# Layer 1 of a four-layer graph network: the row factor of the attention moved from the exponentials to the sum with X1

## The chip, the cores and the metric

The kernel runs on one core of one Trainium2 chip. The metric is the device time of one execution in microseconds (us), lower is better. TensorE is called PE in the profile (PEld is its loading of weights), VectorE is DVE, ScalarE is ACT, GpSimd is POOL and SyncE is SP.

## What is computed

The input is 128 graphs of 128 nodes with 256 features, and a 128x128 adjacency matrix for each. Four attention layers follow each other. Layer 0 and layer 2 have 8 heads, layer 1 and layer 3 have one. The change touches layer 1 alone:

```
# layer 1
q = x @ Wq + bq ;  k = x @ Wk + bk
scores = (q @ k^T) / sqrt(256)
mask   = adj == 0
attn   = softmax(where(mask, -1e18, scores))
attn   = where(mask, 0, attn)
x2     = layer_norm(x + (attn @ x) @ Wc) * gamma + beta
```

The second `where` matters for a row that has no neighbour at all: the softmax would spread it evenly, and the mask makes it zero.

## The kernel before

**Tiling.** Two graphs (G = 2) are worked on together, so there are 64 pairs. A tile holds 128 nodes in the partitions and the two graphs side by side, for example X1 as 128 x 2 x 256 in fp32. Most products are made from fp32 operands cut into two parts (hi and lo), three matmuls for one.

**Order.** The work is software pipelined by hand. Each engine has one function `turn(t)` in which its instructions stand in a fixed order. In turn i an `if t.has(n)` block works on pair i - n: block -1 prepares layer 0 of the next pair, 0 ends layer 0, 1 does layer 1 and the head of layer 2, 2 does layer 2 and the head of layer 3, 3 ends layer 3. So one turn carries parts of five pairs, and every engine executes its list in order. 68 turns are run, 59 of them in a hardware loop. Semaphores order the engines among each other: `t.wait_ge(s, t.now(n))` waits for this turn's work on s, `t.was(n)` for that of the turn before, mostly so that a buffer may be written again.

**Layer 1 on VectorE before** (function `turn` of the vector block): L1162 makes a bias of -1e30 where the adjacency is zero, L1178 adds the row terms to it, L1203 makes MASK1 (1 or 0) from the same adjacency. L966 adds the bias to the scores, negates them into E1 and leaves the minimum in NM1. ACT then makes the exponentials in place in E1 and their row sums SUM1 (L769). L985 takes the reciprocal RS1, and L988 makes A1 = E1 * RS1 * MASK1, one instruction for each graph. PE transposes A1 (L562), ACT copies it to A1T (L788), and PE multiplies it with X1 (L608). DVE cuts the result into CT1 hi and lo (L1040, L1048), PE multiplies with Wc (L378), and L1067 adds X1: Y[1] = PSUM + X1. Behind it come the statistics (L1077, L1082), POOL's 1/sqrt (L1256, L1258), the scaling by DVE (L1101), and POOL's gamma and beta, which give X2 (L1266, L1270).

**Around it.** In the same part of the turn POOL writes X1 of the next pair (L1263), DVE writes OUT (L1093), the row terms U1 (L1109) and X3 (L1117), and PE transposes X3, X1 and X2 (L436), in this order. Earlier in the turn DVE makes KT (L949), for which PE waits at the values of layer 2 (L469).

Of the kernel before, what the change touches and what calls it, by code (L numbers as in the profile page):

```python
# [23 lines left out]
P = 128  # L24
D = 256
C = D // P
G = 2
# [3 lines left out]
SLOTS = 8  # L31
LN_EPS = 1e-5
MASKED = -1.0e30
HUGE = 3.0e38

ALU = mybir.AluOpType
# [8 lines left out]
def build(nc, x, adj, w, out):  # L45
# [6 lines left out]
    with ExitStack() as ctx:  # L52
        def sb(name, *shape, dt=F32):
            return ctx.enter_context(nc.sbuf_tensor(name, [P, *shape], dt))
# [4 lines left out]
        def sems(*names):  # L59
            return [sem(n) for n in names]  # L60
# [7 lines left out]
        class Joined:  # L68
# [7 lines left out]
        work = ctx.enter_context(nc.psum_tensor("work", [P, 4, 512], F32))  # L76
# [8 lines left out]
        ident = sb("ident", P)  # L85
# [25 lines left out]
        X1, X2, X3 = sb("X1", G, D), sb("X2", G, D), sb("X3", G, D)  # L111
# [18 lines left out]
        Y = {l: sb(f"Y{l}", G, D) for l in (0, 1)}  # L130
# [2 lines left out]
        VE = {l: sb(f"VE{l}", G) for l in (0, 1)}  # L133
        RSTD = {l: sb(f"RSTD{l}", G) for l in (0, 1)}
        G1 = sb("G1", C, G * P)
        MASK1, BIAS1 = sb("MASK1", G * P), sb("BIAS1", G * P)
        U1, U1junk = sb("U1", G), sb("U1junk", G, D)
        E1, A1, A1T = sb("E1", G * P), sb("A1", G * P), sb("A1T", G * P)
        NM1, SUM1, RS1 = sb("NM1", G), sb("SUM1", G), sb("RS1", G)
        CT1 = Split("CT1", C, G * P)  # L140
        AC2 = sb("AC2", G, 2)
        F3 = sb("F3", G, D)
# [24 lines left out]
        x_in, adj_in, out_stored = sems("x_in", "adj_in", "out_stored")  # L167
# [11 lines left out]
        g1_ps, s1_ps, a1t_ps, ct1_ps = sems("g1_ps", "s1_ps", "a1t_ps", "ct1_ps")  # L179
# [8 lines left out]
        ot0_hi, ot2_sb, bias0_sb, lnadj2_sb, exp1, exp3, a1t_sb, e3t_sb, ct1_hi = sems(  # L188
            "ot0_hi", "ot2_sb", "bias0_sb", "lnadj2_sb", "exp1", "exp3", "a1t_sb", "e3t_sb", "ct1_hi")
# [8 lines left out]
        rs_sb = {0: sems("rs0a", "rs0b"), 2: sems("rs2a", "rs2b")}  # L198
        v2_sb = sems("v2a_sb", "v2b_sb")
        f3_sb = sems("f3a_sb", "f3b_sb")  # L200
        mask1_sb, nbias1_sb, bias1_sb, t1_all, rs1_sb, a1_sb = sems(
            "mask1_sb", "nbias1_sb", "bias1_sb", "t1_all", "rs1_sb", "a1_sb")
        bias2_sb, ot0_lo, ct1_lo, u3_sb, l3_sb, nm3_sb, rs3_sb, out_sb = sems(
            "bias2_sb", "ot0_lo", "ct1_lo", "u3_sb", "l3_sb", "nm3_sb", "rs3_sb", "out_sb")
        y_sb, stat_sb, mv_sb, z_sb = ({l: sem(f"{n}{l}") for l in (0, 1)} for n in ("y_sb", "stat_sb", "mv_sb", "z_sb"))
# [26 lines left out]
        def by_graph(bank):  # L232

            return work[:, bank].rearrange("p (g d) -> p g d", g=G)
# [77 lines left out]
        @block.sync  # L312
        def _(sp):
            sp.dma_start(X0[:], x_dram[:, 0]).then_inc(x_in, 16)
            sp.dma_start(adjs[:, 0, :].rearrange("p (g k) -> p g k", g=G), adj_dram[:, 0]).then_inc(adj_in, 16)
            for n in ("Wq0", "Wv0", "fc3", "Wk1", "Wq2", "Wv2"):
                sp.dma_start(stage[n], w[n].rearrange("(c p) d -> p c d", p=P)).then_inc(w_in[n], 16)

            sp.wait_ge(dve_const, 1)

            def spread(l):

                for r in range(R):
                    q = slice(r * HD, (r + 1) * HD)
                    sp.dma_start(KD.both[q, :, :, r * P:(r + 1) * P].bitcast(F32).rearrange("p s n k -> p (s n) k"),
                                 KT.both[q].bitcast(F32).rearrange("p s c (g k) -> p (s c g) k", g=G)
                                 ).then_inc(keys_spread[l], 16)

            def turn(t):
                if t.has(-1):  # L330
                    t.apart()
                    t.wait_ge(k_lo[0], t.now(-1))
                    t.wait_ge(s_ps[2][1], t.was(1))
                    t.first_and_last("KD", 0)
                    spread(0)
                if t.has(1):
                    t.apart()
                    t.wait_ge(k_lo[2], t.now(1))
                    t.wait_ge(s_ps[0][1], t.now(-1))
                    t.first_and_last("KD", 1)  # L340
                    spread(2)
                if t.has(-2):
                    t.apart()
                    t.wait_ge(xt_ps[0], t.was(-2))
                    t.wait_ge(x0b_sb, t.was(-2))

                    t.wait_ge(x_in, t.was(-2), 16)
                    v = t.i + 2
                    x_src = x_dram[:, v] if t.fixed else x_dram[:, bass.ds(v, 1)].rearrange("t u g d -> t (u g) d")
                    sp.dma_start(X0[:], x_src).then_inc(x_in, 16)  # L350
                    t.apart()
                    t.wait_ge(adj_in, t.was(-2), 16)

                    t.wait_ge(lnadj2_sb, t.was(0))
                    t.wait_ge(m3_sb, t.was(1))
                    t.wait_ge(mask1_sb, t.was(0))
                    t.wait_ge(nbias1_sb, t.was(0))
                    a_src = adj_dram[:, v] if t.fixed else adj_dram[:, bass.ds(v, 1)].rearrange("q u g k -> q (u g) k")
                    sp.dma_start(t.slot(-2).rearrange("p (g k) -> p g k", g=G), a_src).then_inc(adj_in, 16)
                if t.has(3):  # L360
                    t.apart()
                    t.wait_ge(out_sb, t.now(3))
                    v = t.i - 3
                    dst = out_dram[:, v] if t.fixed else out_dram[:, bass.ds(v, 1)].rearrange("t u g d -> t (u g) d")
                    sp.dma_start(dst, OUT[:]).then_inc(out_stored, 16)


            run(sp, turn, multiples=((2, 16),))
            sp.wait_ge(out_stored, 16 * NP_)


        @block.tensor
        def _(pe):
# [99 lines left out]
            def turn(t):  # L473
# [81 lines left out]
                    values(0, 0, 1)  # L555
                if t.has(1):

                    t.wait_ge(a1_sb, t.now(1))
                    t.wait_ge(bias2_sb, t.now(2))
                    t.first_and_last(2, 4)  # L560
                    for g in range(G):
                        mm = nc.tensor.transpose(work[:, 2, g * P:(g + 1) * P], A1[:, g * P:(g + 1) * P], ident[:])  # L562
                    mm.then_inc(a1t_ps, 1)
                if t.has(-1):

# [134 lines left out]
        def _(act):  # L700
# [62 lines left out]
            def turn(t):  # L763
                if t.has(1):

                    t.wait_ge(t1_all, t.now(1))
                    t.wait_ge(a1_sb, t.was(1))
                    for g in range(G):
                        ins = nc.scalar.activation(E1[:, g * P:(g + 1) * P], E1[:, g * P:(g + 1) * P], ACT.Exp,  # L769
                                                   scale=-1.0, bias=NM1[:, g:g + 1], accum_out=SUM1[:, g:g + 1])  # L770
                    ins.then_inc(exp1, 1)
# [124 lines left out]
        def _(dve):  # L896
# [61 lines left out]
            def turn(t):  # L958
                if t.has(1):

                    t.apart()
                    t.wait_ge(s1_ps, t.now(1))
                    t.wait_ge(bias1_sb, t.now(1))
                    t.wait_ge(a1_sb, t.was(1))
                    for g in range(G):
                        ins = nc.vector.tensor_tensor_reduce(  # L966
                            out=E1[:, g * P:(g + 1) * P], in0=work[:, 1, g * P:(g + 1) * P],
                            in1=BIAS1[:, g * P:(g + 1) * P], scale=-1.0, scalar=HUGE, op0=ALU.add, op1=ALU.min,
                            accum_out=NM1[:, g:g + 1])
                    ins.then_inc(t1_all, 1)  # L970
# [9 lines left out]
                if t.has(1):  # L980

                    t.wait_ge(exp1, t.now(1))
                    t.wait_ge(mask1_sb, t.now(1))
                    t.wait_ge(a1t_ps, t.was(1))
                    nc.vector.reciprocal(RS1[:], SUM1[:]).then_inc(rs1_sb, 1)  # L985
                    t.wait_ge(rs1_sb, t.now(1))
                    for g in range(G):
                        ins = nc.vector.scalar_tensor_tensor(  # L988
                            out=A1[:, g * P:(g + 1) * P], in0=E1[:, g * P:(g + 1) * P], scalar=RS1[:, g:g + 1],
                            in1=MASK1[:, g * P:(g + 1) * P], op0=ALU.mult, op1=ALU.mult)  # L990
                    ins.then_inc(a1_sb, 1)
                if t.has(2):

                    t.apart()
# [68 lines left out]
                if t.has(1):  # L1063

                    t.wait_ge(y_ps[1], t.now(1))
                    t.wait_ge(x2_sb, t.was(1))
                    nc.vector.tensor_tensor(Y[1][:], by_graph(3), X1[:], ALU.add).then_inc(y_sb[1], 1)  # L1067
                if t.has(3):
                    t.wait_ge(exp3, t.now(3))
                    t.wait_ge(out_sb, t.was(3))  # L1070
# [125 lines left out]
                if t.has(-1):  # L1196
                    t.wait_ge(exp_all[0][1], t.now(-1))
                    inverse(0, 1)
                if t.has(0):

                    t.wait_ge(adj_in, t.now(0), 16)
                    t.wait_ge(a1_sb, t.was(0))
                    nc.vector.tensor_scalar(MASK1[:], t.slot(0), 0.0, None, ALU.not_equal).then_inc(mask1_sb, 1)  # L1203
                if t.has(1):

                    t.wait_ge(c2_ps, t.now(1))
# [128 lines left out]
```

## Time and profile before

| | us |
|---|---|
| device time, median of 3 runs | 2342.62 |
| lowest and highest of the runs | 2340.49, 2343.13 |
| span of the profiled execution, first to last instruction | 2340.9 |

The span is that of one execution under the profiler, the runs were timed without it; the median is 1.7 us longer than the span. A busy time in the page counts an instruction from its start to its end, and instructions of one engine overlap a little at their ends, so the distance from one start to the next is shorter than the duration. In a timeline a row such as "x2" merges two neighbouring instructions, and a bracket gives the time in which the engine had stood idle before it, with the releaser. The mean granted TensorE clock of the span is 0.983 of full speed.

### The profile page before, as it was taken

How to read it: one execution, taken by the hardware profiler on the slowest of the kernel's cores; microseconds unless marked ns; L12 is line 12 of the kernel's file. 1: busy time of each engine (PE TensorE's matmuls, PEld its weight loads, DVE VectorE, ACT ScalarE, POOL GpSimd, SP SyncE). 2: the span in 40 equal slices, each digit the busy share in tenths (PEclk: the TensorE clock that was granted, in tenths of full speed). 3: DMA queues.
4: the chain of work that ended last, by engine and by line, in shares of the span. 5: the costliest groups of instructions: out<-in, count | busy, mean ns of one | idle time of the engine just before them, and what ended most of it. 6: DMA issues, size and time to landing. Idle time of an engine off the chain costs nothing. (4 is left out here: it accounts for less than half of the span.)

```text
span 2340.9 us, 61318 instructions
## 1 busy us (share of the span) xinstructions
PE 2143.2 (92%) x18497; PEld 1884.7 (81%) x18497; DVE 2091.3 (89%) x8532; ACT 1707.3 (73%) x6165; POOL 1109.5 (47%) x914
## 2 busy tenths in 40 slices
PE   4699999999999999999999999999999999999986
PEld 3588888888888888888888888888888888888874
DVE  2599999999999999999999999999999999999973
ACT  2477777778778778777777877877877777777762
POOL 1344544544544554454454454454445445445431
PEclk8899999999999999999999999999999999999987
DMA  3122122122212212212212221221221221222210
GB/s 90 25 46 56 38 58 49 44 52 49 54 42 49 58 38 50 57 38 58 50 41 56 49 49 48 49 58 38 49 58 38 54 54 38 58 49 46 51 28 23
DMA packets 195041, 113.50 MB, mean 48 GB/s; under 512 B 11686, under 2 KB 194748, under 8 KB 195004
## 3 DMA queue, kind: packets, MB, share of 16 engines
q1 hardware_dynamic: 193120, 110.67, 20.1%
q0 software_dynamic: 480, 1.05, 0.3%
q10 hardware_dynamic: 1404, 1.32, 0.2%
q8 instruction: 19, 0.31, 0.1%
q14 instruction: 18, 0.15, 0.0%
HBM read 29.11 MB, written 16.78 MB: 20 GB/s over the span
## 5 line engine op out<-in xcount | busy, mean ns | idle before, releaser
L1243 POOL TENSOR_TENSOR E<-E,RS 128x1024 f32<-128x1024 f32 x256 | 488.1, 1907 | 773.3 <-DVE RS L944 767.4
L752 ACT ACTIVATE E<-E,NM 128x128 f32<-128x128 f32 x2048 | 791.1, 392 | 10.0 <-DVE NM L935 10.0
L935 DVE CUSTOM_DVE_ANT_0 E<-score_ps,BIAS 128x128 f32<-128x128 f32 x2048 | 451.1, 284 | 33.4 <-PE score_ps L378 33.2
L752 ACT ACTIVATION_READ_ACCUMULATOR E<-E,NM 128x1 f32 x2048 | 392.6, 192 | 0.0
L378 PE MATMUL score_ps<-KD,QT_hi 128*128 128x512 f32 x1024 | 346.2, 419 | 14.8 <-issue 7.1
L461 PE MATMUL score_ps<-ident,E 128*128 128x128 f32 x2048 | 275.8, 279 | 17.2 <-POOL E L1243 17.1
L469 PE MATMUL work<-ET,V 128*32 128x128 f32 x4096 | 166.4, 280 | 99.0 <-DVE KT L949 81.3
L461 PEld LDWEIGHTS score_ps<-ident,E 128*128 128x128 f32 x2048 | 229.1, 143 | 32.4 <-POOL E L1243 19.4
L469 PEld LDWEIGHTS work<-ET,V 128*32 128x32 f32 x4096 | 98.8, 109 | 170.3 <-issue 126.2
L378 PEld LDWEIGHTS score_ps<-KD,QT_hi 128*128 128x128 f32 x1024 | 174.6, 190 | 56.3 <-issue 25.5
L841 ACT ACTIVATE XT_hi<-work 128x512 fp32r<-128x512 f32 x64 | 38.2, 597 | 227.1 <-PE work L436 227.1
L378 PE MATMUL score_ps<-KD,QT_lo 128*128 128x512 f32 x512 | 202.7, 396 | 0.0
L436 PE MATMUL work<-ident,X 128*128 128x128 f32 x1024 | 164.6, 285 | 26.6 <-DVE X L1117 11.9
L436 PEld LDWEIGHTS work<-ident,X 128*128 128x128 f32 x1024 | 112.7, 143 | 81.8 <-DVE X L1117 39.7
L935 DVE DVE_READ_ACCUMULATOR2_ANT NM<- 128x1 f32 x2048 | 166.7, 81 | 0.0
L835 ACT ACTIVATE ET<-score_ps 128x1024 f32<-128x1024 f32 x64 | 65.6, 1025 | 136.4 <-PE score_ps L461 136.4
L1273 POOL TENSOR_TENSOR XT_lo<-X1T,XT_hi 128x512 fp32r<-128x512 f32 x64 | 83.0, 1298 | 165.9 <-DVE XT_hi L1140 165.9
L1057 DVE TENSOR_SCALAR Y<-Y,MV,RSTD 128x256 f32<-128x256 f32 x128 | 149.6, 1209 | 4.1 <-POOL RSTD L1296 4.1
L378 PE MATMUL work<-wv_hi,XT_hi 128*128 128x258 f32 (+1 forms) x512 | 150.2, 293 | 1.1 <-DVE Y L1067 1.1
L378 PE MATMUL work<-XT_hi,wq_hi 128*128 128x256 f32 x512 | 148.5, 290 | 1.8 <-DVE XT_lo L1002 1.6
L378 PE MATMUL work<-XT_hi,wk_hi 128*128 128x256 f32 x512 | 150.0, 293 | 0.1
L378 PE MATMUL work<-XT_lo,wk_hi 128*128 128x256 f32 x512 | 144.3, 282 | 0.0
(199 smaller groups left out, 6949.3 us busy)
## 6 DMA issues: line engine op xcount, KB each, us to landing
KD<-KT SPq DMA_DIRECT2D x512, 128.0 KB, 2.8
X<-in_x SPq DMA_DIRECT2D x64, 256.0 KB, 2.8
out<-OUT SPq DMA_DIRECT2D x64, 256.0 KB, 2.6
adjs<-in_adj SPq DMA_DIRECT2D x64, 128.0 KB, 2.6
ET<-in_Wk ACTq DMA_DIRECT2D x2, 256.0 KB, 11.2
ET<-in_Wq SPq DMA_DIRECT2D x2, 256.0 KB, 13.6
ET<-in_Wv SPq DMA_DIRECT2D x2, 256.0 KB, 14.7
ET<-in_Wo ACTq DMA_DIRECT2D x1, 256.0 KB, 5.1
```

The costliest lines, as they stand in the source:

```text
L378: mm = nc.tensor.matmul(o, a, b, start=(n == 0), stop=(n == len(terms) - 1))
L436: mm = nc.tensor.transpose(work[:, bank, c * G * P + g * P:c * G * P + (g + 1) * P], x_[:, g, c * P:(c + 1) * P], ident[:])
L461: mm = nc.tensor.transpose(score_ps[:, 2 * g + h // R, (h % R) * P:(h % R + 1) * P], E[l][:, g, h, :], ident[:])
L469: mm = nc.tensor.matmul(work[r * HD:(r + 1) * HD, bank, m * G * P + g * P:m * G * P + (g + 1) * P], V[l][:, g, h * HD:(h + 1) * HD], ET[l] ...
L752: ins = nc.scalar.activation(E[l][:, g, h, :], E[l][:, g, h, :], ACT.Exp, scale=-1.0, bias=NM[l][:, j:j + 1], accum_out=SUM[l][:, j:j + 1])
L835: nc.scalar.activation(turned(2, 1), score_ps[:, 2:4], ACT.Copy).then_inc(et_sb[2][1], 1)
L841: nc.scalar.activation(XT[3].hi[:], by_chunk(0), ACT.Copy).then_inc(xt_hi[3], 1)
L935: ins = nc.vector.tensor_tensor_reduce(out=E[l][:, g, h, :], in0=score_ps[:, g * C + m, r * P:(r + 1) * P], in1=bias[:, g * P:(g + 1) * P] ...
L1057: ins = nc.vector.tensor_scalar(Y[0][:, g, :], Y[0][:, g, :], MV[0][:, g, 0:1], RSTD[0][:, g:g + 1], ALU.subtract, ALU.mult)
L1243: nc.gpsimd.tensor_tensor(E[l][:, g], E[l][:, g], RS[l][:, g * H:(g + 1) * H].unsqueeze(2).to_broadcast([P, H, P]), ALU.mult).then_inc(pro ...
L1273: nc.gpsimd.tensor_tensor(XT[1].lo[:], X1T[:], XT[1].hi[:].bitcast(F32), ALU.subtract).then_inc(xt_lo[1], 1)
```

## The change

The product of the exponentials with the row factor and the mask (A1, MASK1) goes. PE transposes E1 itself. The reciprocal of the sum goes to a new tile INV1. RS1 becomes that reciprocal times a test that is 1 where the row has a neighbour (NM1 under 1e29) and 0 where it has none; this is one instruction on 128x2. Masked entries of a row with neighbours have an exponential of zero anyway. The factor is applied after the product with Wc: the one addition on 128x512 at L1067 becomes two scalar_tensor_tensor on 128x256, PSUM * RS1 + X1. Waits that named `a1_sb` or `mask1_sb` now name `exp1`, `rs1_sb` or `a1t_ps`, or are dropped.

```diff
-        MASK1, BIAS1 = sb("MASK1", G * P), sb("BIAS1", G * P)
+        BIAS1 = sb("BIAS1", G * P)
...
@@ SP, load of the adjacency
-                    t.wait_ge(mask1_sb, t.was(0))
@@ PE, transposition
-                    t.wait_ge(a1_sb, t.now(1))
+                    t.wait_ge(exp1, t.now(1))
                     t.wait_ge(bias2_sb, t.now(2))
...
-                        mm = nc.tensor.transpose(work[:, 2, g * P:(g + 1) * P], A1[:, g * P:(g + 1) * P], ident[:])
+                        mm = nc.tensor.transpose(work[:, 2, g * P:(g + 1) * P], E1[:, g * P:(g + 1) * P], ident[:])
@@ ACT, exponentials
-                    t.wait_ge(a1_sb, t.was(1))
+                    t.wait_ge(rs1_sb, t.was(1))
@@ DVE, scores into E1
-                    t.wait_ge(a1_sb, t.was(1))
+                    t.wait_ge(rs1_sb, t.was(1))
+                    t.wait_ge(a1t_ps, t.was(1))
@@ DVE, after the exponentials
                     t.wait_ge(exp1, t.now(1))
-                    t.wait_ge(mask1_sb, t.now(1))
-                    t.wait_ge(a1t_ps, t.was(1))
-                    nc.vector.reciprocal(RS1[:], SUM1[:]).then_inc(rs1_sb, 1)
-                    t.wait_ge(rs1_sb, t.now(1))
-                    for g in range(G):
-                        ins = nc.vector.scalar_tensor_tensor(
-                            out=A1[:, g * P:(g + 1) * P], in0=E1[:, g * P:(g + 1) * P], scalar=RS1[:, g:g + 1],
-                            in1=MASK1[:, g * P:(g + 1) * P], op0=ALU.mult, op1=ALU.mult)
-                    ins.then_inc(a1_sb, 1)
+                    nc.vector.reciprocal(INV1[:], SUM1[:]).then_inc(inv1_sb, 1)
+                    t.wait_ge(inv1_sb, t.now(1))
+                    t.wait_ge(y_sb[1], t.was(1))
+                    nc.vector.scalar_tensor_tensor(out=RS1[:], in0=NM1[:], scalar=ALL_MASKED, in1=INV1[:], op0=ALU.is_lt,
+                                                   op1=ALU.mult).then_inc(rs1_sb, 1)
@@ DVE, sum with X1
-                    nc.vector.tensor_tensor(Y[1][:], by_graph(3), X1[:], ALU.add).then_inc(y_sb[1], 1)
+                    t.wait_ge(rs1_sb, t.now(1))
+                    for g in range(G):
+                        ins = nc.vector.scalar_tensor_tensor(out=Y[1][:, g, :], in0=work[:, 3, g * D:(g + 1) * D],
+                                                             scalar=RS1[:, g:g + 1], in1=X1[:, g, :],
+                                                             op0=ALU.mult, op1=ALU.add)
+                    ins.then_inc(y_sb[1], 1)
@@ DVE, the mask
-                if t.has(0):
-
-                    t.wait_ge(adj_in, t.now(0), 16)
-                    t.wait_ge(a1_sb, t.was(0))
-                    nc.vector.tensor_scalar(MASK1[:], t.slot(0), 0.0, None, ALU.not_equal).then_inc(mask1_sb, 1)
```

## Rows read from the trace of the kernel before

**Rows 1.** The page: busy time, share of the span and instructions by engine.

```profile
PE 2143.2 (92%) x18497; PEld 1884.7 (81%) x18497; DVE 2091.3 (89%) x8532; ACT 1707.3 (73%) x6165; POOL 1109.5 (47%) x914
```

**Rows 2.** One turn in three windows: length, busy PE, PEld, DVE, ACT, POOL, clock.

```profile
1185.77:1206.96 21.19, 21.19 (x184) 19.39 (x185) 19.48 (x99) 19.75 (x80) 7.59 (x5) 1.00 0.23 56
1206.96:1211.88 4.92, 3.72 (x33) 3.52 (x32) 4.88 (x9) 4.46 (x15) 4.47 (x5) 1.00 0.00 0
1211.88:1220.29 8.41, 7.84 (x74) 5.98 (x74) 8.12 (x27) 2.29 (x4) 5.29 (x6) 1.00 0.31 62
```

**Rows 3.** Waits, whole span: engine, waiting line, releaser: us, times, longest.

```profile
PE work L469 <- DVE KT L949: 81.3, 61, 1.5
...
PEld work L562 <- DVE A L988: 14.7, 63, 1.0
...
PE work L436 <- DVE X L1117: 11.9, 50, 2.2
```

**Rows 4.** Groups by line and shape: count, busy us, mean ns, idle before.

```profile
L1093 DVE SCALAR_TENSOR_TENSOR OUT<-work,RS,X 128x256 f32<-128x256 f32 x128 | 56.1, 480 | 22.0 <-PE work L643 22.0
...
L1067 DVE TENSOR_TENSOR Y<-work,X 128x512 f32<-128x512 f32 x64 | 43.2, 674 | 4.0 <-PE work L378 4.0
L988 DVE SCALAR_TENSOR_TENSOR A<-E,RS,MASK 128x128 f32<-128x128 f32 x128 | 39.3, 348 | 2.2
...
L1157 DVE TENSOR_TENSOR V<-work,bv 128x256 f32<-128x256 f32 x64 | 26.5, 415 | 0.0
...
L1203 DVE TENSOR_SCALAR MASK<-adjs 128x256 f32 x58 | 13.8, 237 | 0.0
```

**Rows 5.** Timeline of DVE, same turn: start, length, instruction, idle before it.

```profile
1211.68 0.67 DVE L1067 TENSOR_TENSOR Y<-work,X 128x512 f32<-128x512 f32 x1
1212.27 0.15 DVE L1071 RECIPROCAL RS<-SUM 128x2 f32<-128x2 f32 x1
...
1214.47 0.88 DVE L1093 SCALAR_TENSOR_TENSOR OUT<-work,RS,X 128x256 f32<-128x256 f32 x2 [0.16 <-PE work L643]
1215.26 1.18 DVE L1101 TENSOR_SCALAR Y<-Y,MV,RSTD 128x256 f32<-128x256 f32 x2
1216.36 0.41 DVE L1109 CUSTOM_DVE_ANT_0 U1junk<-X,wu 128x256 f32<-128x256 f32 x1
...
1216.71 1.49 DVE L1109 CUSTOM_DVE_ANT_0 U1junk<-X,wu 128x256 f32<-128x256 f32 x1
...
1218.13 0.68 DVE L1117 TENSOR_TENSOR X<-work,X 128x512 f32<-128x512 f32 x1
```

**Rows 6.** Timeline of POOL in the same stretch.

```profile
1213.71 0.22 POOL L1256 TENSOR_SCALAR VE<-MV 128x2 f32<-128x2 f32 x1 [1.40 <-issue]
...
1214.68 1.28 POOL L1263 TENSOR_TENSOR X<-Y,beta 128x512 f32<-128x512 f32 x1
1216.52 1.40 POOL L1266 TENSOR_TENSOR Y<-Y,gamma 128x512 f32<-128x512 f32 x1 [0.55 <-DVE Y L1101]
1218.95 1.28 POOL L1270 TENSOR_TENSOR X<-Y,beta 128x512 f32<-128x512 f32 x1 [1.04 <-DVE X L1117]
```

**Rows 7.** Timeline of PE around the transposition of A1.

```profile
1199.40 0.65 PE L469 MATMUL work<-ET,V 128*32 128x128 f32 x16
1199.98 0.44 PE L562 MATMUL work<-ident,A 128*128 128x128 f32 x2
...
1200.79 0.65 PE L469 MATMUL work<-ET,V 128*32 128x128 f32 x16
1201.36 0.50 PE L378 MATMUL score_ps<-KD,QT_hi 128*128 128x512 f32 x1
```

**Rows 8.** Timeline of DVE: its waits around the removed instructions.

```profile
1195.33 0.35 DVE L1209 SCALAR_TENSOR_TENSOR BIAS<-work,AC,LNADJ 128x128 f32<-128x128 f32 x1 [0.34 <-PE work L521]
...
1199.11 0.17 DVE L985 RECIPROCAL RS<-SUM 128x2 f32<-128x2 f32 x1 [0.16 <-ACT E L769]
...
1203.17 0.29 DVE L935 CUSTOM_DVE_ANT_0 E<-score_ps,BIAS 128x128 f32<-128x128 f32 x1 [0.34 <-PE score_ps L378]
```

More of the change, by code:

```diff
@@ L33 @@
 MASKED = -1.0e30
+ALL_MASKED = 1.0e29
 HUGE = 3.0e38
@@ L135, in build @@
         G1 = sb("G1", C, G * P)
-        MASK1, BIAS1 = sb("MASK1", G * P), sb("BIAS1", G * P)
+        BIAS1 = sb("BIAS1", G * P)
         U1, U1junk = sb("U1", G), sb("U1junk", G, D)
-        E1, A1, A1T = sb("E1", G * P), sb("A1", G * P), sb("A1T", G * P)
-        NM1, SUM1, RS1 = sb("NM1", G), sb("SUM1", G), sb("RS1", G)
+        E1, A1T = sb("E1", G * P), sb("A1T", G * P)
+        NM1, SUM1, INV1, RS1 = sb("NM1", G), sb("SUM1", G), sb("INV1", G), sb("RS1", G)
         CT1 = Split("CT1", C, G * P)
@@ L200, in build @@
         f3_sb = sems("f3a_sb", "f3b_sb")
-        mask1_sb, nbias1_sb, bias1_sb, t1_all, rs1_sb, a1_sb = sems(
-            "mask1_sb", "nbias1_sb", "bias1_sb", "t1_all", "rs1_sb", "a1_sb")
+        nbias1_sb, bias1_sb, t1_all, inv1_sb, rs1_sb = sems(
+            "nbias1_sb", "bias1_sb", "t1_all", "inv1_sb", "rs1_sb")
         bias2_sb, ot0_lo, ct1_lo, u3_sb, l3_sb, nm3_sb, rs3_sb, out_sb = sems(
```

## Prediction

> **What bounds the kernel now.** The page comes first: PE is busy 92% and VectorE (DVE) 89% of the span [rows 1]. With two engines so near to full, an average doesn't tell which of them a saving must reach; one turn has to be cut open. I took the turn from 1185.77 to 1220.29, 34.52 us, in the steady part, and cut it where PE's work changes hands [rows 2].
>
> In the first 21.19 us PE is busy 21.19 us. Nobody is waited for; PE alone sets this stretch. It runs from the transposition of X2 to the product with A1T (L608).
>
> In the next 4.92 us PE is busy 3.72 us and DVE 4.88 us. DVE takes the product over, cuts it into CT1, and goes on to KT (L949), for which PE waits at L469. That wait is the largest of PE in the list of waits, 81.3 us in 61 turns [rows 3].
>
> In the last 8.41 us PE is busy 7.84 us and DVE 8.12 us. DVE goes from KT to X3 (L1117), PE waits for X3 at its transposition L436 [rows 3], and POOL makes X2 from 1218.95, released by X3, until 1220.23 [rows 6]; PE then transposes X2, which is where the window ends. So the turn is a closed loop: 21.19 us of PE, 4.92 us of DVE behind PE's L608, 8.41 us of DVE and POOL behind KT. Only what lies in one of these three pieces, on the engine that sets it, moves the time. A saving on DVE in the first piece meets a PE that is full.
>
> **The parts of the change.** First what goes. MASK1 (L1203) is 237 ns, and A1 (L988) is 39.3 us over 64 pairs [rows 4], 0.61 us a turn. Both are in the first piece. Behind MASK1 DVE stands 0.34 us until PE's L521 [rows 8]: without MASK1 it stands some 0.24 us longer and starts at the same time. MASK1 is worth nothing, and its cover is that wait: if PE came 0.34 us earlier it would be worth 0.24 us. Behind A1 come the scores of layer 2's first graph, which may now start up to 0.45 us earlier (0.61 less about 0.15 for the new small instruction, whose size is that of the 128x2 reciprocal at 0.15 us [rows 5]). But already now DVE waits 0.34 us before the second graph for PE's scores [rows 8], so the lead ends there, still inside the PE piece. The small instruction costs nothing for the same reason; were that cover gone, it would cost between 0 and 0.15 us a turn, up to 9.6 us in all.
>
> Then the wait of PE on A1, which the change brings forward. The list of waits puts 14.7 us in 63 turns on the weight load of L562 [rows 3], 0.23 us a turn. I read it as no cost. In the timeline L562 starts 0.58 us after the start of the 16 small matmuls of L469 (1199.40 to 1199.98), and where nothing is waited for, the second L469 of the same turn is followed after 0.57 us (1200.79 to 1201.36) [rows 7]. PE doesn't get to the next group any sooner, so the wait hides in its own pace. E1 is there early enough: the reciprocal, released by the exponentials, starts at 1199.11 [rows 8], and PE comes at 1199.98. Bounds: 0.01 us (the difference of the two distances) and 0.23 us a turn; I take 0.01, the row of the same engine with the same work ahead, and count it as nothing.
>
> Now what is added on the path. L1067 stands behind KT, in the third piece. It becomes two instructions on 128x256 with a scalar by row, of the very shape and operands of OUT (L1093: PSUM, RS, an X tile). From start to next start L1067 takes 0.59 us (1211.68 to 1212.27) and the pair of L1093 0.79 us (1214.47 to 1215.26) [rows 5]; as busy time 43.2 against 56.1 us over 64 pairs [rows 4], which is the same 0.20 us a turn. Bounds: if a half cost only the 415 ns of the plain 128x256 addition L1157 and overlapped as L1093's halves do (2 x 480 less 877 = 83 ns), the pair would take 0.75 us, 0.07 more than the 0.675 us of before; if the halves did not overlap, 0.96 us, 0.29 more. I take 0.20, the row with the same operands.
>
> The Trainium skill, VectorE: DVE Perf Modes, section The TRN2 errata, gives (N+151)/0.96 ns for an fp32 tensor_tensor: 691 ns for 512 columns and 424 ns for 256, so a pair costs 0.157 us more and 64 pairs 10.1 us, by which the time would be 2352.7. The trace has 674 and 480 ns for the two forms, and the trace is used.
>
> Do these 0.20 us reach the end of the piece? The DVE list alone would say no: OUT waits 0.16 us for PE anyway [rows 5]. But a second path goes through POOL. The sum is followed by the statistics, and these release VE at 1213.71, behind it the 1/sqrt, and X of the next pair from 1214.68 to 1215.96 [rows 6]. DVE's two L1101 started at 1215.26 and ended only at 1216.44, 0.48 us after that X [rows 5]. L1101 releases POOL's Y*gamma, 1216.52 to 1217.92, and DVE's second L1109, which took 1.49 us where the first took 0.41, ended 0.28 us behind it; X3 follows at once, at 1218.13 [rows 5, 6]. So DVE's instructions there end when POOL's do, and each step of POOL hangs on the sum. The 0.16 us before OUT is no slack of this chain; all of it moves by 0.20 us, X3 too, and PE, which already waits for X3, waits 0.20 us longer. X2 and its transposition move with it, and the full PE piece behind can't make it up.
>
> The remaining edits cost nothing. The wait of L966 for a1t_ps is for the turn before, some 34 us old; so is that for y_sb[1]. The added wait at the sum is on an instruction of DVE itself 12 us earlier. SP loses a wait of an adjacency load; eight slots are in use and no row here shows PE or DVE waiting for that load. ACT waits for rs1_sb of the turn before in place of a1_sb.
>
> **Sum.** On DVE's books the change saves: 15 (L1203 on 64) + 39.3 - 12.9 (the sum) - 9.6 (the small one) = 32 us of busy time. On the path it costs 64 x 0.20 = 12.8 us. The profiled execution has 2340.9 us, the median of the runs is 1.7 us more; 2340.9 + 12.8 + 1.7 = 2355.4, and with a turn or two at the ends where other things bind, 2355.
>
> **The rivals.**
> One: the wait on A1 is real. If PE's issue after L469 does come sooner once the semaphore is up, 14.7 us come back in the PE piece against 12.8 lost: 2340.7. For it speaks the list of waits, against it the 0.57 and 0.58 us. It decides if L562 follows L469 after less than 0.57 us.
> Two: the added 0.20 us is absorbed before X3, as the DVE list alone suggests (0.16 us before OUT). That gives 2342.6 plus at most 64 x 0.04 = 2.6 us, about 2344. Against it speaks the chain through POOL.
> Three, faster: the 0.45 us that DVE gains ahead of layer 2's scores reaches PE, because something that PE uses at the end of the first piece hangs on DVE and not on PE. 64 x 0.45 = 28.8 less 12.8 gives 2326.6. It decides if DVE no longer waits 0.34 us before the second graph's scores; against it stands PE's 21.19 of 21.19 us. The Trainium skill, Perfetto Trace Analysis, section Identifying the Most-Contended Engine, says to take occupancy for VectorE, weight-load share for TensorE, and to optimize the highest first. That would be DVE here (89% against 81%) [rows 1]. As a mechanism of this kernel it is rival four, which stands on rows alone: the turn follows DVE's busy time, and the 32 us saved come off in full, 2342.6 less 32 is 2310.6. It decides if DVE is busy to the end in every window; in the first it is busy 19.48 of 21.19 us [rows 2].
> That the change would not do what it says has little room: the instructions that go are named, and nothing else makes A1 or MASK1.
>
> **How the numbers follow.** Forecast (2347 to 2361 by the bounds 0.07 and 0.29): 0.74. Rival one 0.09, rival two 0.08, rival three 0.06, rival four 0.03. A measurement of this kernel can tell about 0.2%, 4.7 us, from no change. Slower 0.74, same 0.17, faster 0.09. The forecast alone holds under 8 in 10, so the range goes down to take in rivals one and two: 2340 to 2360; the forecast's own is 2347 to 2360.
>
> **What would show it.** After: the pair at the sum near 0.88 us busy, 0.79 from start to start; VE, X, Y*gamma, L1117 each about 0.20 us later behind KT; PE's wait before L436 for X3, 11.9 us in 50 turns [rows 3], up by about 0.20 us a turn; L562 still 0.57 to 0.58 us behind L469; DVE waiting longer before L1209 and the layer-2 scores; a turn of 34.7 us where it was 34.52. The prediction is wrong if X3 doesn't move against KT, or if the 21.19 us of PE get shorter.

## The result, and the profile after

The changed kernel takes 2353.22 us (median of 4 runs, 2350.99 to 2354.59) against 2341.55 us of the kernel before in the same measurement (median of 4). The ratio is 1.0055, with a 95% interval of 1.0041 to 1.0069: half a per cent slower. The profiled execution has a span of 2349.2 us.

One turn of the changed kernel in the same three windows as [rows 2] (length, busy PE, PEld, DVE, ACT, POOL, clock, and at the end the share and the GB/s of the DMA engines):

```profile
1190.85:1212.03 21.18, 21.18 (x184) 19.43 (x185) 19.07 (x97) 19.73 (x80) 7.55 (x5) 1.00 0.22 56
1212.03:1217.08 5.05, 3.72 (x33) 3.53 (x32) 4.81 (x9) 4.47 (x15) 4.42 (x5) 1.00 0.00 0
1217.08:1225.67 8.59, 7.85 (x75) 5.98 (x75) 8.46 (x28) 2.29 (x4) 5.28 (x6) 1.00 0.30 61
```

The PE piece is 21.18 us where it was 21.19: the removals lie there and give nothing. The last piece, behind KT, has grown from 8.41 to 8.59 us with no more work for PE in it. The middle piece is 0.13 us longer in this turn, but the turn of [rows 2] was one of the short ones of its kernel (34.52 us, the mean is 34.63); the last section comes to that.

The end of the last piece is X3. VectorE's timeline of the turn, to be laid beside [rows 5]; the sum is now L1066, OUT L1095, the scaling L1103, U1 L1111, X3 L1119:

```profile
1216.87 0.86 DVE L1066 SCALAR_TENSOR_TENSOR Y<-work,RS,X 128x256 f32<-128x256 f32 x2
1217.66 0.15 DVE L1073 RECIPROCAL RS<-SUM 128x2 f32<-128x2 f32 x1
...
1219.67 0.88 DVE L1095 SCALAR_TENSOR_TENSOR OUT<-work,RS,X 128x256 f32<-128x256 f32 x2
1220.46 1.36 DVE L1103 TENSOR_SCALAR Y<-Y,MV,RSTD 128x256 f32<-128x256 f32 x2
1221.74 0.41 DVE L1111 CUSTOM_DVE_ANT_0 U1junk<-X,wu 128x256 f32<-128x256 f32 x1
...
1222.08 1.50 DVE L1111 CUSTOM_DVE_ANT_0 U1junk<-X,wu 128x256 f32<-128x256 f32 x1
...
1223.51 0.68 DVE L1119 TENSOR_TENSOR X<-work,X 128x512 f32<-128x512 f32 x1
```

And POOL's, beside [rows 6]:

```profile
1219.09 0.22 POOL L1253 TENSOR_SCALAR VE<-MV 128x2 f32<-128x2 f32 x1 [1.58 <-issue]
...
1220.06 1.28 POOL L1260 TENSOR_TENSOR X<-Y,beta 128x512 f32<-128x512 f32 x1
1221.90 1.40 POOL L1263 TENSOR_TENSOR Y<-Y,gamma 128x512 f32<-128x512 f32 x1 [0.55 <-DVE Y L1103]
1224.34 1.27 POOL L1267 TENSOR_TENSOR X<-Y,beta 128x512 f32<-128x512 f32 x1 [1.04 <-DVE X L1119]
```

Count from the start of the sum. Before it was at 1211.68, after at 1216.87. The next instruction follows after 0.79 us (0.59 before). VE on POOL starts 2.22 us behind the sum (2.03), POOL's X 3.19 (3.00), POOL's Y*gamma 5.03 (4.84), X3 6.64 (6.45). Each step is 0.19 to 0.20 us later. OUT no longer waits for PE, so its start moved by only 0.01 us (2.80 against 2.79), and yet X3 moved by 0.19: the delay went through POOL, and L1103 took 1.36 us where it had taken 1.18.

The waits of the whole span, beside [rows 3] (engine, line, releaser: us, times, longest):

```profile
PE work L469 <- DVE KT L949: 82.2, 61, 1.5
...
DVE BIAS L1206 <- PE work L521: 34.2, 64, 1.5
...
PE work L436 <- DVE X L1119: 25.4, 62, 3.1
...
DVE XT_lo L999 <- ACT XT_hi L792: 20.2, 64, 6.5
...
PEld work L562 <- issue: 12.3, 62, 0.2
```

Two of these as they were before:

```profile
DVE BIAS L1209 <- PE work L521: 24.0, 63, 1.5
...
DVE XT_lo L1002 <- ACT XT_hi L792: 11.0, 6, 6.6
```

PE waits 25.4 us for X3, 13.5 more than before; that is the whole loss, within the runs' spread. VectorE waits longer for PE's L521 in the place where the mask was, and where A1 was it now waits in every turn for ACT's XT_hi (L792), a little further down its list. The idle time ahead of L562 is still there, 12.3 us where it was 14.7, though the exponentials are done by then. Its releaser is now "issue": PE waits for nothing that the profile shows.

### The profile page after: what moved, and what is told of

Read it like the earlier page. It is cut to its first block and busy times, and to the rows that moved or that the text cites. A ratio compares the mean times of both kernels' runs of the same rounds, so it can differ in the third digit from the quotient of the medians.

```text
span 2349.2 us, 61137 instructions
## 1 busy us (share of the span) xinstructions
PE 2139.3 (91%) x18497; PEld 1882.8 (80%) x18497; DVE 2078.5 (88%) x8468; ACT 1706.1 (73%) x6165; POOL 1110.8 (47%) x914
## 5 line engine op out<-in xcount | busy, mean ns | idle before, releaser
L378 PE MATMUL score_ps<-KD,QT_hi 128*128 128x512 f32 x1024 | 345.8, 419 | 14.7 <-issue 6.8
L469 PE MATMUL work<-ET,V 128*32 128x128 f32 x4096 | 166.2, 280 | 99.8 <-DVE KT L949 82.2
L469 PEld LDWEIGHTS work<-ET,V 128*32 128x32 f32 x4096 | 98.7, 109 | 170.8 <-issue 126.7
L436 PE MATMUL work<-ident,X 128*128 128x128 f32 x1024 | 164.8, 285 | 38.4 <-DVE X L1119 25.4
L436 PEld LDWEIGHTS work<-ident,X 128*128 128x128 f32 x1024 | 112.9, 143 | 93.3 <-DVE X L1119 51.7
L1054 DVE TENSOR_SCALAR Y<-Y,MV,RSTD 128x256 f32<-128x256 f32 x128 | 144.1, 1165 | 12.4 <-POOL RSTD L1293 12.3
## 6 DMA issues: line engine op xcount, KB each, us to landing
ET<-in_Wq SPq DMA_DIRECT2D x2, 256.0 KB, 12.3
```

What stands on the lines that cost most here:

```text
L378: mm = nc.tensor.matmul(o, a, b, start=(n == 0), stop=(n == len(terms) - 1))
L436: mm = nc.tensor.transpose(work[:, bank, c * G * P + g * P:c * G * P + (g + 1) * P], x_[:, g, c * P:(c + 1) * P], ident[:])
L469: mm = nc.tensor.matmul(work[r * HD:(r + 1) * HD, bank, m * G * P + g * P:m * G * P + (g + 1) * P], V[l][:, g, h * HD:(h + 1) * HD], ET[l] ...
L1054: ins = nc.vector.tensor_scalar(Y[0][:, g, :], Y[0][:, g, :], MV[0][:, g, 0:1], RSTD[0][:, g:g + 1], ALU.subtract, ALU.mult)
```

## The experiments

The distances below are means over 54 steady turns, from starts in the timeline: the turn (X3 to X3), from CT1 hi (L1040 before) to the sum, from the sum to X3, and from X3 to the next CT1 hi. In e3 the sum is counted from the extra instruction ahead of it. The kernels e5 to e9 are explained further down.

| kernel | ratio to before, 95% | turn us | CT1 hi to sum | sum to X3 | X3 to CT1 hi |
|---|---|---|---|---|---|
| before | 1 | 34.63 | 4.78 | 6.45 | 23.39 |
| the change | 1.0055 [1.0041, 1.0069] | 34.82 | 4.80 | 6.65 | 23.38 |
| e1, sum only | 1.0064 [1.0050, 1.0077] | 34.90 | 4.81 | 6.65 | 23.44 |
| e2, removals only | 1.0005 [0.9995, 1.0014] | 34.57 | 4.72 | 6.46 | 23.38 |
| e3, extra ahead of the statistics | 1.0093 [1.0078, 1.0108] | 34.87 | 4.68 | 6.79 | 23.40 |
| e4, extra behind the statistics | 1.0006 [0.9996, 1.0015] | 34.53 | 4.68 | 6.46 | 23.39 |
| e5, KT ahead of the scaling | 0.9831 [0.9815, 0.9848] | 33.90 | 4.03 | 6.47 | 23.40 |
| e6, U1 moved | 0.9923 [0.9907, 0.9940] | 34.27 | 4.69 | 5.70 | 23.88 |
| e7, both orders | 0.9607 [0.9591, 0.9623] | 33.04 | 4.03 | 5.05 | 23.95 |
| e8, both orders with the change | 0.9642 [0.9626, 0.9658] | 33.20 | 4.02 | 5.08 | 24.11 |
| e9, factor ahead of the transposition | 0.9604 [0.9591, 0.9617] | 33.09 | 4.02 | 5.08 | 23.99 |

**The two halves of the change, each alone.** e1 is the kernel before with the sum in two instructions:

```diff
-                    nc.vector.tensor_tensor(Y[1][:], by_graph(3), X1[:], ALU.add).then_inc(y_sb[1], 1)
+                    for g in range(G):
+                        ins = nc.vector.scalar_tensor_tensor(out=Y[1][:, g, :], in0=work[:, 3, g * D:(g + 1) * D],
+                                                             scalar=ONE[:, g:g + 1], in1=X1[:, g, :],
+                                                             op0=ALU.mult, op1=ALU.add)
+                    ins.then_inc(y_sb[1], 1)
```

> The kernel before, with only the sum with X1 changed: two scalar_tensor_tensor on 128x256 with a scalar of one, in place of one addition on 128x512; A1 and MASK1 stay. Theory (the longer sum sits on the path from KT through POOL to X3, the removals are worth nothing): 64 x 0.19 = 12 us slower than before, the same as the change, Y to X3 6.65 us where it was 6.45. Rival (the removals gave something back inside the change, as 14.7 us for PE's wait on A1 would): this kernel is then slower than the change by that much, 2360 to 2368 us.

Measured: 2349.93 us against 2335.74, 1.0064, which is 14.2 us; sum to X3 6.65 us. The half that adds costs as much as the whole change, within the two intervals.

e2 is the changed kernel with that edit undone:

```diff
-                    t.wait_ge(rs1_sb, t.now(1))
-                    for g in range(G):
-                        ins = nc.vector.scalar_tensor_tensor(out=Y[1][:, g, :], in0=work[:, 3, g * D:(g + 1) * D],
-                                                             scalar=RS1[:, g:g + 1], in1=X1[:, g, :],
-                                                             op0=ALU.mult, op1=ALU.add)
-                    ins.then_inc(y_sb[1], 1)
+                    nc.vector.tensor_tensor(Y[1][:], by_graph(3), X1[:], ALU.add).then_inc(y_sb[1], 1)
```

> The change without its sum: A1 and MASK1 are gone, the factor is computed but not applied, the sum is the one addition on 128x512 of before. What it leaves out: the row factor. Theory: the time of before within 0.1%, since VectorE only waits longer for PE; a turn of 34.63 us. Rival one (PE's wait on A1 was real): 14.7 us faster, about 2327. Rival three and four (VectorE's saved time reaches the end): 16 to 32 us faster.

Measured: 2336.78 us against 2335.74, 1.0005 [0.9995, 1.0014]. The half that removes gives nothing. Two waits of e2 say where it stays:

```profile
DVE BIAS L1201 <- PE work L521: 34.5, 64, 1.5
...
PEld work L562 <- issue: 12.5, 63, 0.2
```

VectorE waits for PE's L521 in place of making the mask. The idle time of the weight load ahead of L562 is as long as in the changed kernel, with another name. From the start of L469 to that of L562 the mean of the steady turns is 0.589 us before and 0.575 in the changed kernel and in e2: the wait on A1 that the list gave as 14.7 us was worth 0.014 us a turn, under 1 us in all. Rivals one, three and four fall with this run.

**Which way the delay takes.** e3 and e4 add the same instruction, an addition of 128x256 from PSUM into a tile that nobody reads, ahead of the sum in e3 and ahead of OUT in e4:

```diff
# e3
+                    nc.vector.tensor_tensor(JUNK[:], work[:, 3, 0:D], X1[:, 0, :], ALU.add)
                     nc.vector.tensor_tensor(Y[1][:], by_graph(3), X1[:], ALU.add).then_inc(y_sb[1], 1)
# e4
+                    nc.vector.tensor_tensor(JUNK[:], work[:, 2, 0:D], X3[:, 0, :], ALU.add)
                     for g in range(G):
                         ins = nc.vector.scalar_tensor_tensor(out=OUT[:, g, :], ...
```

> The kernel before with one addition of 128x256 (PSUM + X1, into a tile nobody reads) directly ahead of the sum with X1, so ahead of the statistics that release POOL. Theory (chain through POOL): the whole step of about 0.33 us arrives at X3, 64 x 0.33 = 21 us slower, about 2363. Rival (the list of VectorE alone, with 0.16 us of slack before OUT): 64 x (0.33 - 0.16) = 11 us, about 2352.

> The kernel before with the same extra addition of 128x256 (PSUM + X3, into a tile nobody reads), now behind the statistics, directly ahead of OUT. Theory: L1101 may start 0.33 us later, about 1215.6 in the turn shown, still before POOL's X ends (1215.96), and ends when POOL lets it: X3 doesn't move, the time is that of before within 0.2%. Rival (the list of VectorE alone): behind the wait for PE there is no slack, 64 x 0.33 = 21 us slower, about 2363.

Measured: e3 2356.59 us, 1.0093, 20.9 us slower; e4 2336.54 us, 1.0006 [0.9996, 1.0015], no change. Four lines of VectorE in e3:

```profile
1218.18 0.41 DVE L1068 TENSOR_TENSOR JUNK<-work,X 128x256 f32<-128x256 f32 x1
1218.51 0.67 DVE L1069 TENSOR_TENSOR Y<-work,X 128x512 f32<-128x512 f32 x1
...
1221.85 1.41 DVE L1103 TENSOR_SCALAR Y<-Y,MV,RSTD 128x256 f32<-128x256 f32 x2
...
1224.96 0.68 DVE L1119 TENSOR_TENSOR X<-work,X 128x512 f32<-128x512 f32 x1
```

and of e4, with POOL's X:

```profile
1210.77 0.42 DVE L1093 TENSOR_TENSOR JUNK<-work,X 128x256 f32<-128x256 f32 x1 [0.15 <-PE work L644]
1211.11 0.87 DVE L1095 SCALAR_TENSOR_TENSOR OUT<-work,RS,X 128x256 f32<-128x256 f32 x2
1211.89 0.85 DVE L1103 TENSOR_SCALAR Y<-Y,MV,RSTD 128x256 f32<-128x256 f32 x2
...
1214.43 0.68 DVE L1119 TENSOR_TENSOR X<-work,X 128x512 f32<-128x512 f32 x1
```

```profile
1210.98 1.29 POOL L1265 TENSOR_TENSOR X<-Y,beta 128x512 f32<-128x512 f32 x1
```

In e4 the extra 0.34 us (1210.77 to 1211.11) are taken out of L1103, which shrinks from 1.18 to 0.85 us and ends, as before, 0.47 us behind POOL's X (1212.27 to 1212.74). In e3 the 0.33 us move the statistics and with them POOL, and all of them arrive at X3. VectorE has the same number of instructions in both. In every steady turn of all these runs the end of this scaling (L1101 before, L1103 here) stays 0.47 or 0.48 us behind the end of POOL's X, whether it takes 0.85, 1.18 or 1.36 us. The Trainium skill, SBUF — State Buffer, section Who interferes with whom, states a rule that would give this: a VectorE instruction in a two-port mode, or one with two SBUF inputs beside a GpSimd instruction that reads SBUF, needs a port pair that it shares with GpSimd, and whoever issues second waits for the whole instruction of the other. The ends in the traces agree; no run here tells this reason from another, and the starts in the traces don't always say who waits (last section).

**Moving the two instructions that wait out POOL.** If order and not load sets the 13 us behind L608, moving instructions on VectorE without removing any must make the kernel faster. e5 puts KT (L949) ahead of the scaling of Y[0] (L1057), which waits out a POOL product of 1.9 us:

```diff
+                if t.has(-1):
+                    t.wait_ge(k_hi[0], t.now(-1))
+                    biased_lo(KT, 0, bk0).then_inc(k_lo[0], 1)
                 if t.has(0):
 
                     t.wait_ge(rstd_sb[0], t.now(0))
...
-                if t.has(-1):
-                    t.wait_ge(k_hi[0], t.now(-1))
-                    biased_lo(KT, 0, bk0).then_inc(k_lo[0], 1)
```

> The kernel before with one swap in VectorE's list: the two KT instructions (L949) stand ahead of the two scalings of Y[0] (L1057), no work added or removed. Theory (the path is VectorE's and POOL's order in the 13.3 us from L608 to X2, where L1057 waits for POOL's 1.9 us product): KT is ready about 1.3 us earlier, PE's wait on KT goes (1.2 us a turn), and the sum with X1 starts about 0.5 us earlier, since L1057 still has to wait out POOL; 64 x 0.5 = 34 us faster than before, about 2302. Rival (VectorE's busy time sets the turn, the order does not matter): no change.

Measured: 2296.61 us against 2336.37, 0.9831 [0.9815, 0.9848]: 39.8 us, where 34 had been worked out. The way from CT1 hi to the sum is 4.03 us instead of 4.78, and PE's wait for KT is gone from the list.

e6 moves the two U1 instructions (L1109) from ahead of X3 to behind XT[2] lo (L1135). Their waits move with them and are left out here:

```diff
-                    for g in range(G):
-                        ins = nc.vector.tensor_tensor_reduce(
-                            out=U1junk[:, g, :], in0=X1[:, g, :], in1=wu1[:], scale=1.0, scalar=0.0, op0=ALU.mult,
-                            op1=ALU.add, accum_out=U1[:, g:g + 1])
...
                     nc.vector.tensor_tensor(XT[2].lo[:], by_chunk(1), XT[2].hi[:].bitcast(F32),
                                             ALU.subtract).then_inc(xt_lo[2], 1)
+                    for g in range(G):
+                        ins = nc.vector.tensor_tensor_reduce(
+                            out=U1junk[:, g, :], in0=X1[:, g, :], in1=wu1[:], scale=1.0, scalar=0.0, op0=ALU.mult,
+                            op1=ALU.add, accum_out=U1[:, g:g + 1])
```

> The kernel before with the two U1 instructions (L1109) moved behind XT[2] lo (L1135), so that X3 no longer stands behind the one that waits out POOL's Y*gamma. Theory: X3 moves 0.8 us ahead, PE's wait for X3 goes (0.3 us in real pace), X2 follows POOL's Y*gamma directly, X2's transposition starts 0.6 us earlier; about 0.2 us is given back where VectorE hands V and AC to PE later; 64 x 0.4 to 0.6 = 28 to 40 us faster, 2296 to 2310. Rival (VectorE's busy time sets the turn): no change.

Measured: 2318.6 us, 0.9923 [0.9907, 0.9940]: 17.8 us, about half of what I had worked out. X3 is 0.75 us nearer to the sum, but the way from X3 to the next CT1 hi has grown from 23.39 to 23.88 us, so more is given back there than the 0.2 us I allowed. Most of it lies at L521, which needs VectorE's U (L1192); the list of waits before has no wait at this line, that of e6 has these:

```profile
PEld work L521 <- issue: 17.8, 58, 0.3
...
PE work L521 <- DVE U L1192: 2.7, 18, 0.2
```

Before, L521 follows the product ahead of it after 0.12 us and starts 0.19 us or more behind the end of U. In e6 it follows after 0.41 us, and always 0.15 us behind the end of U, so it is now U that it waits for: 64 x 0.30 = 19 us. Both edits together are e7, and both on the changed kernel e8.

> Both moves of the two runs beside this one together, on the kernel before. Theory: the pieces add up, 0.9 to 1.6 us a turn, 60 to 100 us faster, 2235 to 2280, until VectorE's own list becomes the bound (32.5 us busy in a turn of 34.5). Rival: the second move meets another bound at once and adds nothing to the first, 2296 to 2310.

> Both moves on the kernel of the change. Theory: if the stretch behind the sum is still the path, it is 64 x 0.19 = 12 us slower than the same moves without the change; if VectorE's whole list has become the bound instead, the 32 us of busy time that the change saves now count, and it is up to 0.5 us a turn, 32 us, faster than the moves without it.

Measured: e7 2243.42 us, 0.9607 [0.9591, 0.9623], 93 us faster than before; a second measurement, beside e9, gave 2241.14 and 0.9589 [0.9576, 0.9602]. e8 2252.57 us, 0.9642 [0.9626, 0.9658], so the change costs 9.2 us here too, where 12 had been worked out. Five lines of VectorE and POOL in e7:

```profile
1159.25 0.88 DVE L949 SCALAR_TENSOR_TENSOR KT<-work,cols,KT 128x256 fp32r<-128x256 f32 x2 [0.64 <-ACT KT L759]
1160.04 1.02 DVE L1060 TENSOR_SCALAR Y<-Y,MV,RSTD 128x256 f32<-128x256 f32 x2
1160.99 0.68 DVE L1067 TENSOR_TENSOR Y<-work,X 128x512 f32<-128x512 f32 x1
...
1166.05 0.69 DVE L1108 TENSOR_TENSOR X<-work,X 128x512 f32<-128x512 f32 x1 [0.29 <-PE work L663]
```

```profile
1167.21 1.27 POOL L1270 TENSOR_TENSOR X<-Y,beta 128x512 f32<-128x512 f32 x1
```

KT now waits for ACT, the scaling takes 1.02 us where it took 2.32 us in the turn of [rows 2], and X3 follows the sum after 5.06 us, waiting for PE. The turn is 33.04 us. X2 now follows POOL's Y*gamma, no longer X3, and there the change bites: PE waits 17.7 us for X2 at L436 in e7, and 27.9 us in e8.

e9 asks whether the removals are worth something in this faster loop, if the factor is not put on the path: e7 without MASK1, with RS1 made as in the change, and

```diff
-                        ins = nc.vector.scalar_tensor_tensor(
-                            out=A1[:, g * P:(g + 1) * P], in0=E1[:, g * P:(g + 1) * P], scalar=RS1[:, g:g + 1],
-                            in1=MASK1[:, g * P:(g + 1) * P], op0=ALU.mult, op1=ALU.mult)
+                        ins = nc.vector.tensor_scalar(A1[:, g * P:(g + 1) * P], E1[:, g * P:(g + 1) * P], RS1[:, g:g + 1],
+                                                      None, ALU.mult)
```

> The kernel with both moves again, on the chip of the run beside it, as its measure: 4% faster than before.

> Both moves, without MASK1 and its product, but with the row factor (zero for a row without neighbours) multiplied into E1 ahead of the transposition by two tensor_scalar on 128x128, and the sum with X1 as before. It saves VectorE the mask (0.24 us) and some of the product, all in the PE-bound stretch. Theory (only the sum is on the path): the time of both moves without it within 0.2%, 2241 to 2248. Rival (with the loop shorter, VectorE's busy time has become the bound): 0.2 to 0.4 us a turn, 13 to 26 us faster.

Measured: 2245.52 us, 4.4 us more than e7's 2241.14 beside it. VectorE's busy time went down from 1970.0 to 1956.8 us and the time did not follow. The trace puts the loss at the wait on A1. The small instruction for RS1 now stands ahead of A1, which is ready 0.06 us later against L469. In e7 and in e9 alike, L562 starts about 0.055 us behind the end of A1; it follows L469 after 0.59 us in e7 and 0.65 us in e9 (means of the steady turns), and 64 x 0.06 is 4 us. The two lists of waits, e7 (the second measurement) and then e9:

```profile
PEld work L562 <- DVE A L988: 14.3, 62, 0.9
```

```profile
PEld work L562 <- DVE A L991: 18.1, 62, 1.1
```

So e9 doesn't show whether the removals alone would be worth a little in this faster loop; the 13 to 26 us of the rival are ruled out. The best kernel of the study is e7, with the old layer 1.

## Why the prediction was right

The forecast was 2355 us; 2353.22 were measured, 11.7 us above before where 12.8 had been worked out. The stated range, 2340 to 2360, takes in rivals one and two as well, which meant no change, so that the time lies in it says little. What bears the forecast out is where the time was lost. Step by step:

- **The three pieces of the turn.** They held. The PE piece is 21.18 us after 21.19, and everything the change removed lies in it. e2 is the measure: 1.0005.
- **MASK1 and A1 at nothing.** VectorE's wait for L521 took the place of MASK1, in the changed kernel and in e2. The lead ahead of layer 2's scores was lost too, but not where it was put down: VectorE's wait for PE's scores stays as it was (33.0 us after 33.2, layers 0 and 2 together), and the lead ends earlier, at ACT's XT_hi, 20.2 us in 64 turns. The sign that VectorE would wait longer before the layer-2 scores did not come; the cover was another one, in the same piece.
- **The wait on A1 read as PE's own pace.** 0.01 us a turn was taken, 0.014 measured. This was the step with the most at stake: taken from the list of waits it is 14.7 us and the forecast would have been no change. The margin was small: in e9, with A1 0.06 us later, the same wait does cost.
- **The sum.** 0.20 us a turn was taken from OUT's form; the groups of the changed kernel give 55.0 us for the 128 instructions against 43.2 us [rows 4], 0.18 us a turn, and X3 moved by 0.19. The small instruction has 160 ns, as was estimated from its neighbour:

```profile
L1066 DVE SCALAR_TENSOR_TENSOR Y<-work,RS,X 128x256 f32<-128x256 f32 x128 | 55.0, 468 | 3.0 <-PE work L378 3.0
...
L987 DVE SCALAR_TENSOR_TENSOR RS<-NM,INV 128x2 f32<-128x2 f32 x64 | 10.3, 160 | 2.2
```

- **The middle piece.** It was taken as unchanged. It is 0.02 us a turn longer on the mean, about 1 us of the loss, by a choice between two outcomes that the forecast knew nothing of (last section). That it came out so small is luck.
- **The chain through POOL.** e3 and e4 show it apart from the change. Rival two, with its 0.16 us of slack, falls.
- **VectorE's books.** 32 us less busy time were worked out; the page has 2078.5 us against 2091.3, 12.8 less. The step had left out that a busy time contains waiting for POOL: L1103 alone has 86.3 us where L1101 had 75.0, which is 11.3 of the 19 us that are missing. The rest was not followed up. Nothing in the time hung on it.

What stays open: e1's turn is some 0.07 us longer than the changed kernel's, between X3 and the next CT1 hi for the most part. Its profile is of the longest of its five executions, 2357.92 us where the other four took 2348.45 to 2351.23, and in it PE is busy 2150.2 us, 2139.3 in the changed kernel; the intervals of the two ratios overlap. Why that execution was longer is not shown.

## What to carry to other kernels

Where two engines are near 90%, cut one steady turn at the points where one engine waits for the other, and ask of each edit in which piece it lies: here the removals lay in the piece that PE fills, and the price in the one that it waits for. A wait in the list is a cost only if the waiting engine starts later than it does where nothing is waited for; compare the distance from start to start with that of a like place. Look at the margin too: the wait on A1 cost 0.014 us a turn before and 0.06 us more once A1 came 0.06 us later. And when an instruction takes a different time in different places, look at what it waits out: changing the order around two pairs of them was worth 4%, eight times what the change cost.

## What the runs showed that was not expected

In one and the same kernel the middle piece comes in two lengths. Before, from CT1 hi to the sum, it is 4.66 us in 10 of the 54 steady turns, that of [rows 2] among them, and 4.80 to 4.82 us in the other 44. What differs is which of VectorE's two scalings (L1057) waits out POOL's product E*RS (L1243). The view of one line gives the shortest, the middle and the longest duration in ns, and the starts of the first and the last instruction. Here are the turn of [rows 2] and a long one, both of the kernel before:

```profile
L1057 DVE TENSOR_SCALAR Y<-Y,MV,RSTD x2: 414/1202/1990, 1208.7 to 1209.0; 128x256 f32<-128x256 f32 x2
...
L1057 DVE TENSOR_SCALAR Y<-Y,MV,RSTD x2: 401/1274/2148, 1381.4 to 1383.5; 128x256 f32<-128x256 f32 x2
```

```profile
1208.75 2.07 POOL L1243 TENSOR_TENSOR E<-E,RS 128x1024 f32<-128x1024 f32 x1
...
1381.53 1.90 POOL L1243 TENSOR_TENSOR E<-E,RS 128x1024 f32<-128x1024 f32 x1
```

In both turns the first scaling starts 0.10 us ahead of the product. In the short one it is done after 0.41 us, the product takes 2.07 us, and the second scaling waits. In the long one the first scaling waits already, 2.15 us, the product takes 1.90, and the sum comes 0.15 us later. The starts differ by some thousandths of a microsecond (0.099 to 0.102 us ahead in the 10 short turns, 0.098 to 0.100 in 30 long ones); what decides is not shown.

There is a second way to the long outcome. VectorE's clip for the next pair (L1045 before, L1042 after) and POOL's VE (L1294, L1291) start within 0.03 us of each other. In the turn of [rows 2] the clip takes longer. DVE and then POOL:

```profile
1207.61 0.36 DVE L1045 TENSOR_SCALAR BIAS<-adjs 128x256 f32 x1
```

```profile
1207.60 0.22 POOL L1294 TENSOR_SCALAR VE<-MV 128x2 f32<-128x2 f32 x1
```

In the changed kernel VE takes longer, POOL's 1/sqrt (RSTD) is later by that, and the scaling waits for it and starts 0.07 us behind the product:

```profile
1212.68 0.28 DVE L1042 TENSOR_SCALAR BIAS<-adjs 128x256 f32 x1
...
1213.87 2.30 DVE L1054 TENSOR_SCALAR Y<-Y,MV,RSTD 128x256 f32<-128x256 f32 x2 [0.20 <-POOL RSTD L1293]
```

```profile
1212.69 0.34 POOL L1291 TENSOR_SCALAR VE<-MV 128x2 f32<-128x2 f32 x1
```

This happens in all 54 steady turns of the changed kernel (4.80 us) and in 14 of the 44 long ones of before. The kernels e3 and e4, which change nothing there, have 48 short turns of 54 (mean 4.68 us), e2 has 32, e1 none. So shifts too small to forecast decide about up to 64 x 0.15 = 10 us. Between before and the change it is 64 x 0.02, about 1 us of the loss. For this kernel a forecast from durations alone is no finer than that, 0.4%.
